# Attention stage of a transformer layer with experts: blocks loaded once into rings, routing done for four tiles together

**Trace summary.** How to read it: one execution, slowest core, us unless ns; L and a number is a source line. 1 busy time by engine, 2 the same in 40 slices (tenths; PEclk the granted TensorE clock), 3 DMA queues, 4 the chain that set the end, 5 groups by cost and what they waited for, 6 DMA issues and landing times. The chain is left out here.

```text
span 1167.4 us, 31956 instructions
## 1 busy us (share of the span) xinstructions
PE 955.2 (82%) x9912; PEld 689.6 (59%) x9913; DVE 768.4 (66%) x2573; ACT 549.7 (47%) x1031; POOL 661.7 (57%) x960
## 2 busy tenths in 40 slices
PE   0767783888878888888888842999999999999995
PEld 0233330355545555555555521888888888888884
DVE  6677675789889899889898641555555455455452
ACT  2454551366556566566565721444344334334331
POOL 6433341356667677667675752266566566566553
PEclk9977795799899899999998865999999999999998
DMA  7578795356556655666666212233232232232322
GB/s 229 175 254 288 247 304 148 80 120 123 107 113 124 116 121 119 119 109 126 120 122 107 61 33 73 22 49 50 49 47 47 49 48 47 49 49 45 49 46 28
DMA packets 151371, 122.94 MB, mean 105 GB/s; under 512 B 52489, under 2 KB 144905, under 8 KB 151116
## 3 DMA queue, kind: packets, MB, share of 16 engines
q1 hardware_dynamic: 132060, 95.23, 33.8%
q0 software_dynamic: 19200, 26.33, 12.5%
HBM read 84.05 MB, written 37.59 MB: 104 GB/s over the span
## 5 line engine op out<-in xcount | busy, mean ns | idle before, releaser
L900 DVE CUSTOM_DVE_ANT_0 junk<-psum,masks 128x384 bf16<-128x384 f32 x512 | 267.1, 554 | 53.1 <-DMA masks<-mask_tab 26.0
L864 ACT ACTIVATE probs<-psum 128x768 f32<-128x768 f32 x256 | 207.3, 811 | 172.1 <-PE psum L1071 168.7
L1323 ACT ACTIVATE gel<-psum,b_col 128x256 f32<-128x256 f32 x312 | 130.7, 470 | 256.1 <-PE psum L1460 255.9
L1299 POOL DMA_INDIRECT out<-y,dst_row x78 | 158.0, 2025 | 159.7 <-DVE y L1410 140.7
L1055 PE MATMUL psum<-ks,qz 112*128 112x384 f16 x512 | 179.9, 353 | 70.7 <-DMA ks<-valid_row 48.9
L1460 PE MATMUL psum<-xT_e,w 128*128 128x256 f16 x1872 | 213.6, 275 | 2.8 <-ACT xT_e L1314 2.8
L1475 PE MATMUL psum<-w,h 128*128 x1872 | 210.6, 273 | 0.0
L801 POOL TENSOR_SCALAR_AFFINE_SELECT probs<-probs 128x256 f32<-128x256 f32 x256 | 107.7, 421 | 175.3 <-ACT probs L864 173.8
L1460 PEld LDWEIGHTS psum<-xT_e,w 128*128 x1872 | 184.1, 98 | 26.1 <-issue 3.2
L1475 PEld LDWEIGHTS psum<-w,h 128*128 128x128 f16 x1872 | 181.2, 98 | 20.7
L1071 PE MATMUL psum<-qz,ks 113*128 113x256 f16 x768 | 133.7, 285 | 0.0
(11 more groups left out here) (150 smaller groups left out, 1202.7 us busy)
## 6 DMA issues: line engine op xcount, KB each, us to landing
w_in<-w SPq DMA_DIRECT2D x32, 512.0 KB, 5.7
vs<-v_rows SPq DMA_DIRECT2D x32, 408.0 KB, 4.6
ks<-k_stack SPq DMA_DIRECT2D x64, 192.0 KB
ks<-k_stack SPq DMA_DIRECT2D x64, 96.0 KB
v_rows<-v_t SPq DMA_DIRECT2D x8, 544.0 KB, 5.5
pe_xs<-pe_tab SPq DMA_DIRECT2D x32, 128.0 KB, 5.3
h_rows<-h_t SPq DMA_DIRECT2D x32, 128.0 KB, 4.1
q_stack<-qk SPq DMA_DIRECT2D x32, 128.0 KB, 2.3
```

Source lines behind the costliest of these rows:

```text
L864: a_.activation(probs[:, p % 4, :, :, :].rearrange("p j a t -> p (j a t)"), flat_pt(p), ACT.Exp, scale=SCALE).then_inc(s_exp, 1)
L900: v_.tensor_tensor_reduce(out=junk[:, s % 2, :], in0=psum[:, s % 2, 0:3 * P], in1=masks[:, r, :], scale=1.0, scalar=-3.0e38, op0=ALU.add, ...
L1299: nc.gpsimd.indirect_dma_start(k.out, bass.IndirectOffsetOnAxis(dst_row[:, u, h:h + 1], 0), y[:, u, h, :], None, compute_op=ALU.add).then_ ...
L1323: nc.scalar.activation(gel[:, u % 2, f, :], psum[:, bank, at:at + SLOT], ACT.Gelu_apprx_tanh, bias=k.b1_col[:, bass.ds(e * FC + f, 1)], sc ...
```

**Old kernel.**

| what | us |
|---|---|
| median of 3 runs (lowest to highest) | 1171.52 (1162.11 to 1182.83) |
| profiled execution, its time | 1169.27 |
| its span in the profile | 1167.4 |
| first raw score starts | 191.4 |
| last transposed score starts | 675.3 |
| stretch 220 to 600 us: TensorE, VectorE, ScalarE, GpSimd busy of 380 | 319.92, 331.28, 238.23, 251.20 |
| the same stretch: granted clock of TensorE, busy share of the DMA engines | 0.96, 0.59 |

**Computes.**

```python
# B, S, D = 2, 2048, 256; H, W, E = 16, 128, 8; nb = S // W
h = emb_table[x] + positions
qkv = (layernorm(h) @ Wqkv + bqkv).reshape(B, S, 3, H, 16)
...   # kwin, vwin: each block of 128 with its neighbours, zeros beyond the ends
scores = einsum('bhnqd,bhnkd->bhnqk', qb, kwin) / sqrt(256)
mask = (abs(kpos - qpos) <= W) & (kpos >= 0) & (kpos < S)
attn = softmax(where(mask, scores, -1e30))
h = h + einsum('bhnqk,bhnkd->bhnqd', attn, vwin) @ Wout + bout
x = layernorm(h)
top, idx = top_k(softmax(x @ Wg + bg), 2)
top = top / (top.sum() + 1e-8)
h = h + sum over e of combine_w[e] * (gelu(x @ W1[e] + b1[e]) @ W2[e] + b2[e])
```

**Change tried.** Padding in HBM and the per-tile masks go: a tile at the end of a sequence now works on two key blocks instead of three. Key blocks come two at a time into a ring of eight blocks, queries into a ring of six, values into a ring of six, so each block is loaded once; where a tile's keys wrap around the ring, its raw score takes two matmuls. Residual rows have three buffers, the normalised rows two. The gate's maximum, index and exponentials stay per tile; one-hot rows, weights, membership, positions and their stores to the lists are made once for four tiles, with the running counts inside the four summed by accumulating matmuls. Loops and declarations are cut here.

```diff
-BLOCKS = B * (NB + 2)
-PADDED = BLOCKS * P
...
+KEY_CHUNKS, QUERY_CHUNKS, VALUE_CHUNKS = 4, 3, 3
+RESIDUALS = 3
...
-                pool.wait_ge(s_zero, 6)
-                for b in range(B):
-                    for blk in (b * (NB + 2), b * (NB + 2) + NB + 1):
-                        for a in range(2):
-                            pool.dma_start(k_stack[a, :, blk * P:(blk + 1) * P].rearrange("(c p) t -> p c t", p=P),
-                                           zero16[:].rearrange("p (c t) -> p c t", c=2)).then_inc(s_pad, 16)
-                        pool.dma_start(v_rows[blk * P:(blk + 1) * P, :], zero32[:]).then_inc(s_pad, 16)
+                pool.wait_ge(s_zero, 5)
                 for h in range(HALVES):
                     pool.dma_start(out[TOKENS + h * P:TOKENS + (h + 1) * P, :], zero32[:, 0:D]).then_inc(s_pad, 16)
...
-        ks = sb("ks", [P, RING, PAIRS, 3 * P], F16)
-        qz = sb("qz", [P, RING, PAIRS, 2, P], F16)
-        vs = sb("vs", [P, 2, 3, H, VW], F32)
-        masks = sb("masks", [P, 2, 3 * P], BF16)
-        hh = sb("hh", [P, 2, D], F32)
+        ks = sb("ks", [P, PAIRS, KEY_CHUNKS * TWO], F16)
+        qz = sb("qz", [P, PAIRS, 2, QUERY_CHUNKS * TWO], F16)
+        vs = sb("vs", [P, 2 * VALUE_CHUNKS, H, VW], F32)
+        masks = sb("masks", [P, 3 * P], BF16)
+        hh = sb("hh", [P, RESIDUALS, D], F32)
...
+        def key_blocks(t):
+
+            return [b for b in (t - 1, t, t + 1) if b // NB == t // NB]
+
+        def key_at(b):
+
+            return b % (2 * KEY_CHUNKS) * P
+
+        def query_at(t):
+
+            return t % (2 * QUERY_CHUNKS) * P
...
-            def load(i, u):
-
-                t = i * RING + u
-                wait(sp, s_pv, (t - RING) * QUADS + QUADS)
-                at = t * P + (t // NB) * 2 * P
-
...
+            def load_keys(c):
+
+                slot = c % KEY_CHUNKS
+                wait(sp, s_pt, (2 * (c - KEY_CHUNKS) + 3) * PAIRS)
                 for a in range(2):
                     for to, parts in ((0, 2), (2, 1)):
+                        sp.dma_start(ks[a * 64 + to * DH:a * 64 + (to + parts) * DH, :, slot * TWO:(slot + 1) * TWO],
+                                     k.k_stack[a, 0:parts * P, c * TWO:(c + 1) * TWO].rearrange("(r p) t -> r p t", p=PAIRS))\
+                          .then_inc(s_keys[slot], 16)
...
+            def load_values(c):
+                slot = c % VALUE_CHUNKS
+                wait(sp, s_pv, (2 * (c - VALUE_CHUNKS) + 3) * QUADS)
+                sp.dma_start(vs[:, 2 * slot:2 * slot + 2, :, :].rearrange("p j h w -> p j (h w)"),
+                             k.v_rows[c * TWO:(c + 1) * TWO, :].rearrange("(j p) n -> p j n", p=P)).then_inc(s_vl[slot], 16)
...
             def body(t):
+                if known(t, -3):
+                    store_x(t - 3)
                 if known(t, 1):
-                    max_row(*tile(t, 1)[:2])
-                if known(t, 3):
-                    load(*tile(t, 3)[:2])
-                    load_mask(*tile(t, 3)[:2])
-                if known(t, 1):
-                    load_values(*tile(t, 1)[:2])
-                if known(t, -3):
-                    store_x(*tile(t, -3)[:2])
+                    max_row(t + 1)
+                if t % 2 == 1 and known(t, 5):
+                    load_keys((t + 5) // 2)
+                if t % 2 == 0 and known(t, 4):
+                    load_queries((t + 4) // 2)
+                if t % 2 == 1 and known(t, 3):
+                    load_values((t + 3) // 2)
+                if known(t):
+                    load_residual(t)
                 if known(t, -2):
-                    store(*tile(t, -2)[:2])
-                if known(t):
-                    load_residual(*tile(t)[:2])
-
-            for t in range(3):
-                sp.wait_ge(s_zero, t + 1)
-                sp.wait_ge(s_zq, t + 1)
-                load(0, t)
-                load_mask(0, t) if t < 2 else None
-            sp.wait_ge(s_zero, RING)
-            sp.wait_ge(s_zq, RING)
-            load_values(0, 0)
-            max_row(0, 0)
-            load_mask(0, 2)
+                    store(t - 2)
...
+            sp.dma_start(masks[:], k.mask_tab.bitcast(BF16)).then_inc(s_mask, 16)
+            sp.wait_ge(s_zero, PAIRS // 2)
+            sp.wait_ge(s_zq, PAIRS // 2)
+            load_keys(0)
+            load_queries(0)
+            load_keys(1)
+            sp.dma_start(ks[ONES_ROW:ONES_ROW + 1, :, :], k.valid_row).then_inc(s_ones, 16)
+            load_queries(1)
+            load_keys(2)
+            load_values(0)
+            max_row(0)
+            load_values(1)
...
+            def scatter(n, tiles, choices):
+
+                held(pool, k.s_passed, (s_pos, n + 1))
+                r = n % 2
+                for i in tiles:
+                    for c in choices:
+                        at = i * TOPK + c
+                        g_.indirect_dma_start(k.lists, bass.IndirectOffsetOnAxis(pos_t[:, r, at:at + 1], 0), entry[:, r, i, c, :], None)\
+                          .then_inc(s_sc1[r], 16)
 
...
+                blocks = key_blocks(t)
+                only = 2 if len(blocks) == 2 else 1
+                if blocks[0] == t - 1:
+                    g_.affine_select(out=pr[:, 0, :, :], in_=pr[:, 0, :, :], compare_op=ALU.is_ge, fill=0.0, base=0,
+                                     pattern=[[0, 2], [-1, P]], channel_multiplier=1).then_inc(s_sel, only)
+                if blocks[-1] == t + 1:
+                    last = pr[:, len(blocks) - 1, :, :]
+                    g_.affine_select(out=last, in_=last, compare_op=ALU.is_ge, fill=0.0, base=0,
+                                     pattern=[[0, 2], [1, P]], channel_multiplier=-1).then_inc(s_sel, only)
...
+                    for n, (first, count) in enumerate(BATCHES):
+                        i = t - 5 - (first + count - 1)
+                        if n < len(BATCHES) - 1 and p in (1, 2) and 0 <= i < count:
+                            scatter(n, (i,), (p - 1,))
+                        if n == len(BATCHES) - 1 and p == 7 and i == -1:
+                            scatter(n, range(count), range(TOPK))
...
+            def batch(n, step):
+
+                first, count = BATCHES[n]
+                r, pairs = n % 2, count * TOPK
+                hots = hot[:, r, 0:pairs, :]
+                by_tile = hots.rearrange("p (t c) e -> p t c e", c=TOPK)
 
                 def made(m):
+                    wait(dve, s_bt, n * BATCH_STEPS + m + 1)
+
+                if step == "indices":
+                    wait(dve, s_gi, first + count)
+                    v_.tensor_copy(chosen[:, 0:pairs].rearrange("p (t c) -> p t c", c=TOPK), gi[:, r, 0:count, 0:TOPK]).then_inc(s_bt, 1)
+                if step == "one_hot":
                     made(0)
+                    v_.tensor_tensor(hots, k.iota_e[:].unsqueeze(1).to_broadcast([P, pairs, E]),
+                                     chosen[:, 0:pairs].unsqueeze(2).to_broadcast([P, pairs, E]), ALU.is_equal).then_inc(s_bt, 1)
+                if step == "sums":
+                    wait(dve, s_ge, (first + count) * 2)
+                    v_.scalar_tensor_tensor(out=both[:, 0, 0:count], in0=sums[:, r, 0:count, 0], scalar=1e-8, in1=sums[:, r, 0:count, 1],
+                                            op0=ALU.mult, op1=ALU.add).then_inc(s_bt, 1)
+                if step == "inverse":
+                    made(2)
+                    v_.reciprocal(both[:, 1, 0:count], both[:, 0, 0:count]).then_inc(s_bt, 1)
+                if step == "weights":
                     made(3)
+                    wait(dve, s_sc1[r], entries_before(n))
+                    v_.tensor_tensor(entry[:, r, 0:count, :, 1].bitcast(F32), ex[:, r, 0:count, :],
+                                     both[:, 1, 0:count].unsqueeze(2).to_broadcast([P, count, TOPK]), ALU.mult).then_inc(s_bt, 1)
+                if step == "tokens":
+                    v_.tensor_copy(entry[:, r, 0:count, :, 0],
+                                   k.token_no[:, first:first + count].unsqueeze(2).to_broadcast([P, count, TOPK])).then_inc(s_bt, 1)
+                if step == "members":
+                    made(1)
+                    wait(dve, s_rank, n)
+                    v_.tensor_tensor(member[:, 0:count, :], by_tile[:, :, 0, :], by_tile[:, :, 1, :], ALU.add).then_inc(s_mem, 1)
+                if step == "ranks":
+                    wait(dve, s_rank, n + 1)
+                    wait(dve, s_pos, n)
+                    v_.tensor_tensor(placed[:, 0:count, :], psum[:, 7, 16:16 + count * E].rearrange("p (t e) -> p t e", e=E),
+                                     k.base[:, r, :].unsqueeze(1).to_broadcast([P, count, E]), ALU.add).then_inc(s_bt, 1)
+                if step == "base":
+                    v_.tensor_tensor(k.base[:, 1 - r, :], psum[:, 7, 16 + count * E:16 + (count + 1) * E], k.base[:, r, :],
+                                     ALU.add).then_inc(s_bt, 1)
+                if step == "products":
+                    made(6)
```

(184 more changed lines are left out.)

158 lines of the change are left out of this document (48 added, 110 removed).

**Predicted.** It took the attention stage (461.4 us, 32 tiles) as bound by TensorE and VectorE blocking one another in turn, neither full. 48 us won, less added costs, left about 35 us net: 1135 us, range 1100 to 1165.

**Outcome.** The kernel now needs 4.5% less time.

| | before | after |
|---|---|---|
| median us (runs, lowest to highest) | 1173.47 (4, 1162.11 to 1182.83) | 1117.14 (4, 1114.68 to 1118.13) |
| ratio, 95% interval | | 0.9548 (0.9476 to 0.9620) |
| span of the profiled execution | 1167.4 | 1115.4 |
| first raw score starts | 191.4 | 197.8 |
| first to last transposed score | 213.9 to 675.3 (461.4) | 218.5 to 619.0 (400.5) |

The kernel is 4.5% faster; the ratio is of the fast runs and leaves out the one before at 1182.83 us. Of the 52.0 us of span, the transposed scores' stretch gives 60.9; the entry takes back 4.6 (the first transposed score is at 218.5 for 213.9) and the drain, from the last transposed score to the experts, 5.5.

A forecast was written before the change was run, and what follows sets the result against it.

The forecast's parts named there:

- the entry: Before the first score: all four key memsets, 5.5 us, and more loads ahead of it, about 5 us lost.
- the drain: After the last tiles: the last batch stores eight lists at once, 1.0 us each, some 5 us of them bare.
- The load term: Attention stage: TensorE's 30.2 us wait for the last load of a tile's stacks should nearly vanish.
- Relief of VectorE: Attention stage: fewer small routing instructions, about 2 us of relief a tile, cutting TensorE's wait for maxima by say 8 us.
- Ends of the sequences: Attention stage: four tiles at sequence ends do two blocks for three, about 2.5 us each, 10 us won.
- The wrapped keys: Attention stage: four tiles whose keys wrap the ring pay a second matmul per score, 3 us lost in all.
- The gate's chain: Attention stage: the gate stays per tile, so TensorE's 17.0 us wait for its exponentials is kept.
- The other side: Attention stage: removed waits reappear as waits for maxima or exponentials, giving 1180 us; within 2% 0.23, slower by over 2% 0.07.

The follow-up runs named there:

- the first experiments: Kernel after: routing one tile at a time 1127.22 us, two residual buffers 1116.66 us; kernel before: routing of four tiles 1176.7 us, third residual buffer 1182.86 us.

**Why the prediction was right, and where its reasons were not.**

The forecast was 1135 us (1100 to 1165), faster by over 2% with chance 0.70; measured were 1117.14 us. Direction and range hold; against the 1171.5 us that the forecast started from, the gain was 54 us where about 35 were summed. In the profiled executions the attention stage, from first to last transposed score, fell by 60.9 us. Kernels that had only a part of the change divide this into 33.6 us for the order of the loads, 12.3 for the rest of the rings, the ends of the sequences included, and 15.0 for the routing of four tiles together; the forecast had 30.2, 10 less 3, and 8.

**The main cause is that the loads had no lead in the one DMA queue: put ahead of one small transfer, with the same bytes and issues, they took the old kernel from 1181.2 to 1135.6 us.** In the kernel before, the stacks (keys and queries) of tile t+3 stood in the queue behind the row of maxima of tile t+1, and their slot came free only early in step t. From there the nine loads took 5.8 us to issue and some 4 us to land, and the first score of the next step needed them. The loop was 14.1 us in the step that was followed. With the loads put ahead, a full step, of a tile in the middle of a sequence, takes 13.6 us, so the loop was at least as long as the work and left no slack: of 24 steps before, 11 lasted 13.9 us on average, and 13, with a lower clock, 15.8. The version with the loads ahead also had a third residual buffer, which alone changed nothing (ratio 1.0021); from that version to it, the wait for loads between 219 and 619 us went from 33.0 to 3.6 us. The rings do the same in another way: a chunk is requested early in step t and first read in step t+2, so there the loop has almost two steps of room, and a full step with routing one tile at a time again takes 13.6 us. With the key and query loads of the new kernel split in two, nearly doubling their issues, the time stayed at 1117.7 us.

**"With one load for two tiles, half as many issues and a third of the key bytes, the 30.2 us should nearly vanish": the outcome held, the reason is not what the runs show.** The wait vanished, but a longer lead alone removes it at unchanged bytes and issues. Whether half the issues at the old lead would have been enough too was not tried; by the loop's own sum, half of 5.8 us of issue is more than the 1.3 us that the new order took out of it. Nor is the amount shown to be without effect on the landing: around the longest wait the DMA engines' busy share was 1.11, 1.15 and 0.95 in windows of two microseconds.

**The load term was sized too low, because it left out TensorE's clock.** I took the visible wait, 30.2 us, and the order of the queue alone shortened the stage by 33.6 us in the profiled executions (461.4 to 427.8 us), and by 43.3 us against an execution of the old kernel with the third buffer (471.1 us, waits for loads 36.3 us). The two parts of the 33.6 are 15.5 us of busy time, for the same 5143 instructions of TensorE at a clock of 0.99 for 0.95, and 18.1 us of idle time. Waits for loads fell by 26.6 us, so 8.5 us came back as other idle time. At the longest wait for a load the granted clock fell from 1.00 to 0.50, from 2.4 to 1.2 GHz, for the next microseconds. In the kernel after the clock is 0.99 over the stage. The Trainium skill, in "TensorE: Matmul & The Clock Gate", section "HAM oscillation — how this bites in real kernels", tells of matmul loops in which each wait for a DMA lets the clock fall to half, so that work after the wait starts slow. This trace agrees where it was followed: after a wait of 3.05 us the clock was 0.67 and then 0.50.

**Relief of VectorE, 8 us: sized too low, and only there once the loads are out of the way.** On the new loads the routing of four tiles together shortens the stage from 415.5 to 400.1 us, by 15.4 us, all of it idle time of TensorE; its wait for row maxima between 219 and 619 us is 14.1 us with it and 21.4 without. The drain takes 5.0 us of this back, so that the time falls by 10.6 us (1127.2 us with batches of one tile, 1116.7 with four and two residual buffers). On the old loads the same batching gave a ratio of 0.9967: the loop through the queue set the step, and the work that VectorE was spared (391.0 to 341.3 us busy) did not shorten it.

**Ends of the sequences, 10 us: somewhat too much.** With routing one tile at a time in both, and full steps of equal length, the four steps around the end of the first sequence took 53.8 us where the end tiles worked on three key blocks and 50.3 us where they worked on two; the last four steps took 51.0 and 47.0 us. That is 7.4 us; the share of the very first tile is not separated. The wrapped keys, 3 us, are not seen: the steps of the new kernel with a second matmul per score took 12.7 to 13.1 us, a full step 12.9.

**The gate's chain, the entry and the drain held.** The forecast kept the gate's wait, and it fell only from 17.8 to 13.4 us. The first transposed score came 4.6 us later, 5 forecast; the four key memsets, priced at 5.5 us from the old tiles, are smaller now and took 3.8. The drain became 5.5 us longer, 5 forecast; the new kernel stores the last four tiles' lists in eight issues in a row.

**The other side came only in part.** It was feared that the removed time would return as waits for maxima or exponentials, which would have left the kernel at 1180 us. With the loads put ahead in the old kernel the wait for maxima did grow, from 16.1 to 20.5 us in the stage, but far less than the waits for loads fell. In the new kernel neither grew: 14.2 us for maxima, 13.4 for exponentials (17.8 before).

What stays open: the 8 us between the old kernel with its loads ahead and the rings with routing one tile at a time (1135.6 to 1127.2 us) have no run that takes them apart; the step lengths put most of them at the ends of the sequences. Why some loads land later than others was not followed either.

**What to carry to other kernels.**

When a transfer is waited for in most rounds of a loop, first draw the loop: what frees the buffer, what stands ahead in the queue, issue, landing, first reader. If that sum is as long as a round, less work for an engine outside the loop does not help, as here, and a longer lead, or just another order in the queue, may be all that is needed. Price a recurring wait on TensorE with the busy time that it costs at the lower clock, not by its idle time alone, and expect a part of the idle time to come back at the next wait.

**What was not expected of the hardware.**

A DMA issue of a stack on this queue held it for about 0.6 us at all three sizes tried: 608 ns at the median for the key loads before and 607 both for the chunks after and for their halves. In the loop that was followed, the time to issue, 5.8 us, was more than half of the 10 us between the first load's issue and the last one's landing. The kernel before also scatters more from run to run: 19 runs beside the first experiments lie 1.1% apart (1174.01 to 1187.55 us), the 4 of the kernel after 0.3%. That fits a pace that hangs on when loads land, but it was not tested. The kernel before took 1181.2 us at the median beside the experiments and 1171.5 us beside the first measurement of the change; kernels like the one after took 1117 us beside both.
